# Projection on half rows, merged units and batched products with V in the attention of a post-norm layer

## The diff under test

The projection of the next pair is written as 32 steps of two products, each on 64 rows (the lower rows into `Pq[b]`, the upper into `Pq[b ^ 1]`; after 16 steps the banks change sides), 4 steps behind the scores of units 2 to 5, 2 behind 6, and the rest behind 7 to 10. Short chunks are merged two by two, so a pair has 18 units of 1024 elements each. The products with V stand in eight batches per pair, all of `Po[0]` ahead of all of `Po[1]`, and `Po[0]` is released by a semaphore of its own. VectorE's order of masks, division and rope is changed to match.

```diff
--- before.py
+++ after.py
@@ -37,21 +37,30 @@
 
 
 
+
 UNITS = []
-for _b, _kcs in ((0, [[0], [1], [2], [3], [4, 5], [6, 7]]),
-                 (1, [[_k] for _k in range(12)] + [[12, 13], [14, 15]])):
-    for _ks in _kcs:
-        _lo = max(0, _ks[0] // 2 - 4 * _b)
-        UNITS.append((_b, _ks, _lo, 512 - 128 * _lo, _ks[0] // 2 >= 4 * _b))
+for _b, _us in ((0, [[(0, 0)], [(1, 0)], [(2, 1), (6, 3)], [(3, 1), (7, 3)], [(4, 2), (5, 2)]]),
+                (1, [[(_k, 0)] for _k in range(10)] + [[(10, 1), (14, 3)], [(11, 1), (15, 3)],
+                                                       [(12, 2), (13, 2)]])):
+    for _us1 in _us:
+        _segs, _o = [], 0
+        for _kc, _lo in _us1:
+            _segs.append((_kc, _lo, _o, 512 - 128 * _lo))
+            _o += 512 - 128 * _lo
+        UNITS.append((_b, _segs, _us1[0][0] // 2 >= 4 * _b))
 NU = len(UNITS)
-LASTU = [5, 19]
-MASKED = [u for u in range(NU) if UNITS[u][4]]
+FIRSTU = [0, 5]
+LASTU = [4, 17]
+MASKED = [u for u in range(NU) if UNITS[u][2]]
 NM = len(MASKED)
 R = 8
 
-PV_AT = {5: [0], 6: [1, 2], 7: [3, 4], 8: [5], 12: [6, 7], 13: [8], 14: [9, 10], 15: [11],
-         16: [12, 13], 17: [14], 18: [15, 16], 19: [17]}
-Q_STEP = {1: (0, 0), 2: (0, 4), 3: (0, 8), 4: (0, 12), 8: (1, 0), 9: (1, 4), 10: (1, 8), 11: (1, 12)}
+PV_AT = {6: [0, 1, 2, 3, 4], 12: [5, 6], 13: [7, 8], 14: [9, 10], 15: [11, 12], 16: [13], 17: [14, 15]}
+
+
+Q_AT = {2: (0, 4), 3: (4, 8), 4: (8, 12), 5: (12, 16), 6: (16, 18), 7: (18, 22), 8: (22, 26), 9: (26, 29),
+        10: (29, 32)}
+WO_AT = {7: (0, 4), 8: (4, 8), 9: (8, 12), 10: (12, 15)}
 
 SEQ = [(0, 0), (1, 0), (0, 1), (1, 1)] + [(c, th) for c in range(2, NH) for th in range(2)]
 DONE = [max(q for q, s in enumerate(SEQ) if s[0] == c) + 1 for c in range(NH)]
@@ -169,7 +178,8 @@
         s_wd = [sem(f"wd{i}") for i in range(GRP)]
         s_one, s_k, s_v, s_q, s_vcp, s_rope, s_rd = (
             sem(n) for n in ("one", "k", "v", "q", "vcp", "rope", "rd"))
-        s_s, s_e, s_m, s_pv, s_nt, s_norm = (sem(n) for n in ("s", "e", "m", "pv", "nt", "norm"))
+        s_s, s_e, s_m, s_pv, s_qh, s_nt, s_na, s_norm = (
+            sem(n) for n in ("s", "e", "m", "pv", "qh", "nt", "na", "norm"))
         s_y, s_res, s_bn, s_ag, s_sq, s_rs, s_nb, s_xn, s_tp, s_xbv, s_xba, s_xf = (
             sem(n) for n in ("y", "res", "bn", "ag", "sq", "rs", "nb", "xn", "tp", "xbv", "xba", "xf"))
         s_dg, s_du, s_dd, s_g, s_u, s_silu, s_a, s_dn, s_tm, s_ev, s_o, s_oh, s_out = (
@@ -295,94 +305,109 @@
 
 
         def pe_scores(t, p, u):
-            b, kcs, lo, w, masked = UNITS[u]
+            b, segs, masked = UNITS[u]
             n, gp = NU * p + u, p // 4
             if n >= 2:
                 t.wait_ge(s_e, n - 1)
-            if u == 0 or u == 6:
+            if u in FIRSTU:
                 t.wait_ge(s_rd, 16 + 2 * p + b + 1)
-            for i, kc in enumerate(kcs):
+            for kc, lo, o, w in segs:
                 for e in range(2):
-                    mm = t.matmul(Ps[n % 2][:, e * 512 + i * w: e * 512 + (i + 1) * w],
+                    mm = t.matmul(Ps[n % 2][:, e * 512 + o: e * 512 + o + w],
                                   kT[64 * e:64 * e + 64, gp * S + kc * 128: gp * S + (kc + 1) * 128],
                                   qT[p % 2][64 * e:64 * e + 64, b * 512 + lo * 128:(b + 1) * 512],
                                   start=True, stop=True)
             mm.then_inc(s_s, 1)
 
-        def pe_pv(t, p, u):
-            b, kcs, lo, w, masked = UNITS[u]
-            n, gp = NU * p + u, p // 4
-            t.wait_ge(s_e, n + 1)
-            if masked:
-                t.wait_ge(s_m, NM * p + MASKED.index(u) + 1)
-            if (u == 0 or u == 6) and p + b >= 1:
-                t.wait_ge(s_norm, 2 * p + b)
-            for i, kc in enumerate(kcs):
-                for e in range(2):
-                    o = (n % R) * 1024 + e * 512 + i * w
-                    mm = t.matmul(Po[e][:, lo * 128:512],
-                                  Vst[:, kc * 768 + gp * 192 + 64 * e: kc * 768 + gp * 192 + 64 * e + 128],
-                                  ExpT[:, o:o + w],
-                                  start=(u == 0 or u == 6), stop=(u in LASTU and i == len(kcs) - 1))
-            mm.then_inc(s_pv, 1)
+        def pe_pv(t, p, units):
+            gp = p // 4
+            for e in range(2):
+                for u in units:
+                    b, segs, masked = UNITS[u]
+                    n = NU * p + u
+                    if e == 0:
+                        t.wait_ge(s_e, n + 1)
+                    if e == 0 and masked:
+                        t.wait_ge(s_m, NM * p + MASKED.index(u) + 1)
+                    if u in FIRSTU and p + b >= 1:
+                        t.wait_ge((s_na, s_norm)[e], 2 * p + b)
+                    for kc, lo, o, w in segs:
+                        c = (n % R) * 1024 + e * 512 + o
+                        v0 = kc * 768 + gp * 192 + 64 * e
+                        mm = t.matmul(Po[e][:, lo * 128:512], Vst[:, v0:v0 + 128], ExpT[:, c:c + w],
+                                      start=(u in FIRSTU), stop=(u in LASTU and kc == segs[-1][0]))
+                    if e == 1:
+                        mm.then_inc(s_pv, 1)
+
+        def pe_q_half(t, p, n):
+            turn, dc = n // 16, n % 16
+            for r in range(2):
+                b = r ^ turn
+                rows = slice(64 * r, 64 * r + 64)
+                rhs = Xf[rows, dc * S + b * 1024: dc * S + (b + 1) * 1024].rearrange(
+                    "p (s c) -> p s c", c=256)[:, :, 0:128]
+                mm = t.matmul(Pq[b][:].rearrange("p (s c) -> p s c", c=128),
+                              Wq[p % 3][rows, dc * 128:(dc + 1) * 128], rhs,
+                              start=(n == 0), stop=(n == 31))
+            return mm
 
         def pe_attn(t):
             for p in range(NP):
                 for u in range(NU):
                     pe_scores(t, p, u)
-                    if u < 2:
-                        if p == 0 and u == 0:
-                            t.wait_ge(s_vcp, 16)
-                        if p >= 1:
-                            pe_pv(t, p - 1, 18 + u)
-                    for w in PV_AT.get(u, ()):
-                        pe_pv(t, p, w)
-                    if u in Q_STEP and p < NP - 1:
-                        b, dc = Q_STEP[u]
-                        if dc == 0:
+                    if u in Q_AT and p < NP - 1:
+                        lo, hi = Q_AT[u]
+                        if lo == 0:
                             t.wait_ge(s_wq[(p + 1) % 3], 16 * ((p + 1) // 3 + 1))
                             if p >= 1:
-                                t.wait_ge(s_rope, 3 * (16 + 2 * p + b) + 2)
-                        mm = pe_q(t, p + 1, b, Pq[b][:], range(dc, dc + 4))
-                        if dc == 12:
-                            mm.then_inc(s_q, 1)
-                    if u in Q_STEP and p == NP - 1 and Q_STEP[u][0] == 1:
-                        dc = Q_STEP[u][1]
-                        if dc == 0:
+                                t.wait_ge(s_rope, 3 * (16 + 2 * p + 1) + 2)
+                        if lo == 16:
+                            t.wait_ge(s_qh, p + 1)
+                        for n in range(lo, hi):
+                            mm = pe_q_half(t, p + 1, n)
+                        if hi == 16:
+                            mm.then_inc(s_qh, 1)
+                        if hi == 32:
+                            mm.then_inc(s_q, 2)
+                    if u in WO_AT and p == NP - 1:
+                        if u == 7:
                             t.wait_ge(s_wo[0], 16)
                             t.wait_ge(s_rope, 3 * 48)
-                        pe_wo_tile(t, 0, 0, range(dc, min(dc + 4, 15)))
-            pe_pv(t, NP - 1, 18)
-            pe_pv(t, NP - 1, 19)
+                        pe_wo_tile(t, 0, 0, range(*WO_AT[u]))
+                    if u == 1 and p == 0:
+                        t.wait_ge(s_vcp, 16)
+                    if u == 1 and p >= 1:
+                        pe_pv(t, p - 1, [16, 17])
+                    if u in PV_AT:
+                        pe_pv(t, p, PV_AT[u])
+            pe_pv(t, NP - 1, [16, 17])
 
         def act_attn(a):
             for p in range(NP):
                 for u in range(NU):
-                    b, kcs, lo, w, masked = UNITS[u]
                     n = NU * p + u
                     a.wait_ge(s_s, n + 1)
                     if n >= R:
                         a.wait_ge(s_pv, n - R + 1)
-                    w2 = w * len(kcs)
-                    a.activation(ExpT[:, (n % R) * 1024:(n % R + 1) * 1024].rearrange(
-                                     "p (e c) -> p e c", c=512)[:, :, 0:w2],
-                                 Ps[n % 2][:].rearrange("p (e c) -> p e c", c=512)[:, :, 0:w2],
+                    a.activation(ExpT[:, (n % R) * 1024:(n % R + 1) * 1024], Ps[n % 2][:],
                                  AF.Exp, bias=np.float32(EXPB), scale=np.float32(0.125)).then_inc(s_e, 1)
 
```

(41 more changed lines are left out.)

## The program it belongs to

```
x = layernorm(x + attention(x, Wq, Wk, Wv, Wo))      # x: 4 x 2048 x 2048, 32 query heads, 8 key heads of 64
    q, k = rope(x @ Wq), rope(x @ Wk);  v = x @ Wv
    probs = softmax(causal(q @ k.T / 8));  out = (probs @ v) @ Wo
x = layernorm(x + down(silu(gate(x)) * up(x)))       # hidden 5632, weights are int32 minus 128, times a scale
```

## The kernel as it stood

| | us |
|---|---|
| time, median of 3 (lowest to highest) | 1555.48 (1555.3 to 1555.54) |
| the profiled execution's own time | 1554.81 |
| its span, slowest core (all cores) | 1553.2 (1550.9 to 1553.2) |
| PE busy | 1515.9 (98%) |
| DVE busy | 722.0 (46%) |
| ACT busy | 413.1 (27%) |
| mean granted clock, all cores | 0.993 to 0.994 |

### Its profile

One profiled execution on the slowest core, in us unless ns is written; L12 is line 12 of the kernel. 1 busy time (PEld: TensorE's weight loads), 2 busy tenths in 40 slices (PEclk: granted clock), 3 DMA queues, 4 the chain that ended last, 5 costly groups with the idle time before them and its releaser, 6 DMA issues.

```text
span 1553.2 us, 20911 instructions; the slowest of 8 cores (1550.9 to 1553.2 us)
## 1 busy us (share of the span) xinstructions
PE 1515.9 (98%) x7424; PEld 647.6 (42%) x7424; DVE 722.0 (46%) x1262; ACT 413.1 (27%) x468; POOL 107.9 (7%) x194
## 2 busy tenths in 40 slices
PE   5899999999999999999999999999999999999997
PEld 2344333333333445544444444444444444444443
DVE  0344676677676435532155222255222255222287
ACT  0102878877887203410100001100001000010022
POOL 6000000000000000011100110100111000011000
PEclk9999999999999999999999999999999999999999
DMA  9960101111103991287710567700767700777223
GB/s 169 161 93 14 28 16 28 28 23 20 28 1 55 234 192 62 34 136 113 113 27 1 92 112 122 115 8 1 110 113 114 112 1 8 115 122 109 41 84 133
DMA packets 39267, 119.98 MB, mean 77 GB/s; under 512 B 3712, under 2 KB 12032, under 8 KB 37376
## 3 DMA queue, kind: packets, MB, share of 16 engines
q0 software_dynamic: 32992, 98.68, 40.2%
q1 hardware_dynamic: 6176, 19.97, 3.7%
HBM read 208.91 MB, written 8.39 MB: 140 GB/s over the span
## 4 chain that ended last, share of the span: by engine, by line
PE 88%; DVE 4%; DMA 3%; ACT 3%; issue 2%; POOL 1%; DVEq 0%; ACTq 0%; POOLq 0%
PE Bk L544 39%; PE Bk L578 15%; PE Po L323 8%; PE Pq L199 7%; PE Bk L440 7%; PE Ps L306 5%; PE Bk L190 3%; PE Bk L183 3%; DMA Xf<-x 3%; ACT ExpT L367 2%; DVE X L640 1%; DVE Tmp L637 1%; DVE Stat L493 1%; PE Pt L434 0%; PE Bk L199 0%
## 5 line engine op out<-in xcount | busy, mean ns | idle before, releaser
L544 PE MATMUL Bk<-Xb,Wg 128*128 128x512 bf16 x1408 | 318.3, 379 | 0.0
L544 PE MATMUL Bk<-Xb,Wu 128*128 128x512 bf16 x1408 | 318.3, 379 | 0.0
L367 ACT ACTIVATE ExpT<-Ps 128x1024 bf16<-128x1024 f32 (+1 forms) x320 | 295.1, 938 | 73.7 <-PE Ps L306 70.9
L578 PE MATMUL Bk<-Wd,At 128*128 128x512 bf16 x1408 | 304.5, 379 | 0.0
L608 DVE SCALAR_TENSOR_TENSOR At<-Bk,Su,Gs 128x512 bf16<-128x512 f32 x88 | 66.1, 751 | 441.7 <-PE Bk L544 438.7
L588 ACT ACTIVATE Gs<-Bk,Sg 128x512 bf16<-128x512 f32 x88 | 60.5, 687 | 763.3 <-PE Bk L544 763.3
L578 PEld LDWEIGHTS Bk<-Wd,At 128*128 128x128 bf16 x1408 | 137.7, 98 | 166.2
L544 PEld LDWEIGHTS Bk<-Xb,Wu 128*128 128x128 bf16 x1408 | 137.7, 98 | 165.9
L544 PEld LDWEIGHTS Bk<-Xb,Wg 128*128 128x128 bf16 x1408 | 137.7, 98 | 165.6
L323 PE MATMUL Po<-ExpT,Vst 128*128 128x512 bf16 (+3 forms) x768 | 165.4, 332 | 2.6 <-DVE AoT L402 1.9
L637 DVE TENSOR_TENSOR Tmp<-Bk,SdB 128x512 f32<-128x512 f32 x128 | 88.2, 689 | 89.6 <-PE Bk L578 89.4
(11 more groups left out here) (64 smaller groups left out, 730.5 us busy)
## 6 DMA issues: line engine op xcount, KB each, us to landing
Wg<-wg POOLq DMA_DIRECT2D x44, 512.0 KB, 10.4
Wu<-wu POOLq DMA_DIRECT2D x44, 512.0 KB, 12.5
Wd<-wd POOLq DMA_DIRECT2D x44, 512.0 KB, 6.9
Wq<-wq POOLq DMA_DIRECT2D x16, 512.0 KB, 6.3
Wo<-wo POOLq DMA_DIRECT2D x4, 2048.0 KB, 25.1
X<-xt SPq DMA_DIRECT2D x4, 2048.0 KB, 42.8
out<-X SPq DMA_DIRECT2D x7, 1024.0 KB, 3.9
Xf<-x POOLq DMA_DIRECT2D x12, 512.0 KB, 54.5
```

Of the source, the lines that this page charges most:

```text
L367: a.activation(ExpT[:, (n % R) * 1024:(n % R + 1) * 1024].rearrange("p (e c) -> p e c", c=512)[:, :, 0:w2], Ps[n % 2][:].rearrange("p (e c ...
L544: mm = t.matmul(out[:], w[:, dc * 128:(dc + 1) * 128], Xb[:, dc * NO + th * 512: dc * NO + (th + 1) * 512], start=(dc == 0), stop=(dc == 15))
L578: mm = t.matmul(Bk[4 + k % 4][:], At[s][:, tt * 128:(tt + 1) * 128], Wd[s][:, fq * 512:(fq + 1) * 512], start=(s == 0), stop=(s == GRP - 1))
```

## Forecast, written ahead of the run

TensorE was taken as the limit; 2.4 us fewer passages per pair, less waits for ScalarE and masks, bring the period from 22.2 to near 21.0 us. Over about 15 pairs that is 18 us: 1555.5 - 18 = 1537.5, predicted 1537, 1523 to 1551.

## On the chip

Run time went down by 1.0%.

The change makes the kernel 1% faster: 1539.4 us against 1555.5 us, a ratio of 0.990 with a 95% interval of 0.9886 to 0.9913. The prediction was 1537, range 1523 to 1551. Times in this document are medians of the runs in the chip's faster state; over all four runs of the changed kernel, one of them in the slower state, the median is 1540.3 us.

What follows compares the result with a forecast made beforehand.

Steps and rivals of the forecast that it cites:

- TensorE is the limit before: Stage of the sixteen pairs: TensorE busy 39.96 of 40 us, against 32.85 us of work on ScalarE and 28.02 on VectorE.
- The halves of the projection run side by side: Projection products of 64 rows overlap; if not, 6.9 us more per pair, near 1640 us; slower had 0.08.
- 24 passages at 0.10 us, 2.4 us: Per pair on TensorE, changes between full and half rows fall from up to 40 to 16, saving 2.4 us.
- The period of a pair before is 22.2 us: Kernel before: 36 exponentials in 40 us, at 20 units per pair, give 22.2 us per pair.
- A period of 21.0 us after, by waits for ScalarE of about 0.9 us and for masks of 0.2: Per pair after: TensorE's 19.8 to 20.1 us plus these waits, at u = 11, u = 0 and masks behind the division.
- Nothing of the last pair: End of the stage: no separate term for the last pair; only 1.2 us less in about 15 pairs, 18 us.

## Looking back

### Why the prediction was right, and which terms were off

The forecast was 1537 us; 1539.4 us was measured (1540.3 as the median of all four runs), 16 us faster than before. The main cause of the gain is the one named: per pair of heads TensorE changes between products of 128 rows and products of 64 rows 16 times instead of 40, and each such passage costs it 0.107 us. It shows in the stretch itself: a scores group with its four full-row projection products took 1.28 us, the same work on half rows takes 1.08. And it shows by taking it back: with only the projection put on full rows again, and merged units, batches and all else of the change kept, the kernel took 1561.3 us against 1557.2 for the kernel before on the same chip, and the period of a pair went from 21.43 back to 22.73 us (22.95 before). All of the gain was gone. The Trainium skill has the rule, in "TensorEngine Tiling (Array Packing)", Key Properties: a change of tiling mode drains TensorE. The trace agrees in that each change costs time, 0.107 us here.

Step by step:

- *TensorE is the limit before.* Right: 39.96 of 40 us busy, and no wait of TensorE for another engine stands in the profile of 160 to 470 us.
- *The halves of the projection run side by side.* Right, also while they accumulate for 16 steps and then swap banks: eight products in 0.86 us. The swap itself costs about 0.1 us per pair, which the forecast did not have.
- *24 passages at 0.10 us, 2.4 us.* Right in kind and size; 24 x 0.107 is 2.6 us of the sum.
- *The period of a pair before is 22.2 us.* Wrong. I divided 40 us by the 36 exponentials of the window, which counts pieces cut at its edges. From one pair to the next it is 22.95.
- *A period of 21.0 us after, by waits for ScalarE of about 0.9 us and for masks of 0.2.* Nearly: 21.43, at 1.2 us above TensorE's estimated sum of 20.2. The waits for ScalarE stand where I put them and are as long as I had them, 0.96 us per pair: 0.69 ahead of unit 12's scores, after the batch of five units with V, during which ScalarE is without work for 2.12 us (I had about 1), and 0.27 between the scores of units 0 and 1. The 0.2 us for masks did not come: the profile of the changed kernel shows no wait of TensorE for VectorE from 160 to 470 us. With exponentials of half the length the period was 20.66, so 0.77 us of it is the exponential's length. The saving is thus 1.52 us per pair and not 1.2, and over the 15 pairs ahead of the last 22.4 us and not 18.
- *Nothing of the last pair.* The term that I left out, and it hid the error above. The last pair takes 30.2 us instead of 24.6, so that the stage of the pairs is only 16.8 us shorter. There TensorE fills its gaps with products with Wo. It now asks for Wo behind unit 7 and not unit 8, 10 us into the pair instead of 12. The transfer waits for the last rope, and since both halves of the projection now end together and masks stand between the pieces of the rope, it is issued 0.6 us after the pair's first scores instead of 4.5 us before them. TensorE stands 6.5 us for it, and then works in part at half clock, four products in 1.86 us instead of 1.03. With these products moved to units 14 to 17 the stage was 4.4 us shorter.

Two terms were off by 4.4 and 5.6 us in opposite directions, and so the total came out only some 2 us low. That closeness is luck; the mechanism of the gain is not.

What the forecast did not see is how little each part does by itself. Half rows alone, in the order of before, remove 12 passages, 1.3 us, and gain 0.41 us in the period and nothing in the time (0.9992, 0.998 to 1.0004). The trace shows where the other 0.9 us went: 0.61 in two waits for a division by VectorE, ahead of the first product with V of each block of queries, and 0.27 in a wait for a mask. In their last pair they lose 5 us more. Merged units and batches alone remove 8 passages, 0.9 us, gain 0.2 us in the period, lose 6 us in the last pair (30.6 us instead of 24.6) and are 0.26% slower. Both together remove 24, more than 12 and 8, since in the order of before only six of the eight projection pieces stand without a product with V beside them, and in the batched order eight of nine; only those lose both passages. And each of these versions has a period 0.8 to 1.3 us above TensorE's sum, for the most part waits for the division, for a mask or for ScalarE, where the kernel before has 0.2 us. My reading of the three, argued from these sums and not tested by itself: this slack is used up once, so that of 2.6 us saved 1.5 arrive, and of 1.3 or 0.9 little.

I had put the loss of the half rows alone on two single waits, and both readings fell. With the first product with V one unit later the waits for the division went from 6.6 to 1.2 us (all pairs from 160 to 470 us together), and 6.3 us of waits for ScalarE came in; with the products with Wo later in the last pair of that kernel the wait for the transfer went, and waits for ScalarE and a division took its place. In these two kernels the wait that the profile names had another of the same size right behind it. What remains open: which of merging, batching and the release of each head by itself lets the larger cut through; merging and the release were not tried alone.

### What to carry to other kernels

Where products of 128 and of 64 rows take turns, count the passages and put work of one kind together; a product over 128 rows can be cut into two of 64 in different banks without loss, if its neighbours are of 64 (here eight halves took the same 0.86 us as four whole ones without their passages). Then count what the next engines need: of 2.6 us cut from TensorE's sum here 1.5 arrived, of 1.3 only 0.4. Parts that look worthless alone may pay together, and a part's share can't be read from a run of it alone. Take the last round of a pipeline apart from the others: what fills its gaps there may wait for a transfer that a shorter round no longer hides, or that a reordering has made later.

### What was not expected of the hardware

- The price of a passage is the same in every kernel here, whichever way: 0.32 us instead of 0.22 from scores to full-row products, 0.96 to 0.97 instead of 0.86 back, and none between a projection and a product with V, both of 128 rows.
- After TensorE had been idle for 6.5 us in seven, the granted clock of the next seven busy microseconds was 0.60 on average, so that the wait cost more than its length: twelve products with Wo at 1.86, 1.89 and 1.66 us for each four, about 2.3 us more than at the full clock. The Trainium skill describes such a return to the lower clock after an idle stretch ("TensorE: Matmul & The Clock Gate", Why this matters for your kernels); the trace agrees.
- The clock also fell without such a long idle stretch. With the products with Wo moved to the end of the last pair, TensorE stood for 1.11 us at most at a time, waiting for ScalarE, and the mean granted clock from 484 to 491 us was 0.52. In the kernel before it was 0.52 from 498 to 503 us, after 1.90 us of idle and some shorter ones.
